# A router in a two-layer perceiver: its tables loaded earlier, layer-norm moments of all rows taken first, and a new order of norms, transposes and logits

### What is the reference?

```python
def _layernorm(x, axis=-1, eps=1e-05):
    m = jnp.mean(x, axis=axis, keepdims=True)
    v = jnp.var(x, axis=axis, keepdims=True)
    return (x - m) / jnp.sqrt(v + eps)

def _L0_ffn_ref(x, router_w, router_b, weights1, bias1, weights2, bias2):
    ...
    x_flat = x.reshape(-1, d)
    n = x_flat.shape[0]
    logits = x_flat @ router_w.T + router_b
    routed_idx = jnp.argmax(logits, axis=-1)

    def expert_mlp(w1, b1, w2, b2):
        h = jax.nn.relu(x_flat @ w1 + b1)
        return jax.nn.relu(h @ w2 + b2)
    y_all = jax.vmap(expert_mlp)(weights1, bias1, weights2, bias2)
    out_flat = y_all[routed_idx, jnp.arange(n)]
    return out_flat.reshape(b, k, d)
...
    x = x + _L0_xattn_ref(_layernorm(x, axis=-1), ctx_1024, ctx_1024, L0_xattn_Wq, ...)
    x = x + _L0_attn_ref(_layernorm(x, axis=-1), L0_attn_Wq, ...)
    x = x + _L0_ffn_ref(_layernorm(x, axis=-1), L0_ffn_router_w, L0_ffn_router_b, ...)
    x = x + _L1_xattn_ref(_layernorm(x, axis=-1), ctx_1024, ctx_1024, L1_xattn_Wq, ...)
    x = x + _L1_attn_ref(_layernorm(x, axis=-1), L1_attn_Wq, ...)
    x = x + _L1_ffn_ref(_layernorm(x, axis=-1), L1_ffn_gate_w, ...)
    return x
```

### Which lines change?

A new class places the router's tables, and the normed rows, in the part of a later stage's buffer that lies behind the key weights; the eight table loads are issued from the stage of the first attentions, right behind its own first loads. In the router, the moments of the 16 tiles are taken in three groups (tiles 0 to 3, 4 to 7, 8 to 15) ahead of all choices, each group with its own shift; ScalarE takes norm and copies of one pass in turn instead of the norm of the next pass ahead of the copies; TensorE takes the logits of a pass ahead of the transposes of the next one; the fill of the zeros tile comes behind the moments of the first group.

```diff
--- before.py
+++ after.py
@@ -222,7 +222,7 @@
-def small_attentions(nc, tag, X, g, dram, over_heads, layers, x_rest=None, slots=None):
+def small_attentions(nc, tag, X, g, dram, over_heads, layers, x_rest=None, slots=None, tables_of_next=None):
@@ -346,6 +346,8 @@
                                 sp.dma_start(*x_rest).then_inc(g["x_rest"], 16)
+                    if tables_of_next is not None:
+                        tables_of_next.begin(sp)
                     for ly in layers:
...
@@ -784,7 +786,30 @@
-def routed_ffn0(nc, tag, X, g, dram, nxt):
+class RouterTables:
+    def __init__(self, sem, region, dram):
+        a = Carve(region)
+        self.router, self.bias = a.sb("router_w", [P, KT, NE0]), a.sb("router_b", [P, NE0])
+        self.iota, self.before = a.sb("iota", [P, NE0]), a.sb("before", [P, P])
+        self.thresholds, self.pads = a.sb("thresholds", [P, TILES]), a.sb("pad_rows", [P, TILES0])
+        self.tile_no = a.sb("tile_no", [1, TILES0])
+        self.xn = a.sb("xn", [P, TILES, XE])
+        self.loaded = sem("tables_loaded")
+        self.loads = [(self.router[:, :, :], dram["ffn0_rT"].rearrange("(k p) n -> p k n", p=P)),
+                      (self.bias[:, :], dram["ffn0_rb"].partition_broadcast(P)),
+                      (self.iota[:, :], dram["iota32"]), (self.before[:, :], dram["before"]),
+                      (self.thresholds[:, :], dram["thresholds"]), (self.pads[:, :], dram["pad_rows"]),
+                      (self.tile_no[:, :], dram["tile_no0"]), (self.xn[:, :, D:XE], dram["row_no"].unsqueeze(2))]
+        self.all_loaded = 16 * len(self.loads)
+    def begin(self, sp):
+        for dst, src in self.loads:
+            sp.dma_start(dst, src).then_inc(self.loaded, 16)
+def routed_ffn0(nc, tag, X, g, dram, nxt, pre):
@@ -795,25 +820,20 @@
         ys = nc.dram_tensor("y_rows0", (1 + TOK + TILES0 * P, D), F32, kind="Internal").ap()
-        XN = sb("xn", [P, TILES, XE])
+        XN = pre.xn
         W0 = sb("w_experts", [P, NE0, FW])
...
         E32 = sb("tile_expert", [1, TILES0], U32)
-        PAD = sb("pad_rows", [P, TILES0])
+        PAD = pre.pads
         HT = [sb(f"hidden_t{i}", [H0 + 1, 2, P]) for i in range(2)]
-        s_w, s_zf, s_z, s_sc, s_one = (sem("router_loaded"), sem("slots_zeroed"), sem("zeros"), sem("rows_scattered"),
-                                       sem("ones_made"))
+        s_zf, s_z, s_sc, s_one = sem("slots_zeroed"), sem("zeros"), sem("rows_scattered"), sem("ones_made")
         s_w0 = sem("experts_loaded")
...
             a2 = Scope(nc, ctx2, tag + "r")
-            RW = a2.sb("router_w", [P, KT, NE0])
-            RB = a2.sb("router_b", [P, NE0])
-            IOTA = a2.sb("iota", [P, NE0])
-            TRI = a2.sb("before", [P, P])
+            RW, RB, IOTA, TRI, TH, TN = pre.router, pre.bias, pre.iota, pre.before, pre.thresholds, pre.tile_no
             ONE = a2.sb("ones", [P, P])
             ZR = a2.sb("zeros", [P, XE])
-            TH = a2.sb("thresholds", [P, TILES])
             XT = [a2.sb(f"xt{i}", [P, KT, CH]) for i in range(2)]
...
@@ -829,41 +849,36 @@
             EF = a2.sb("tile_expert_f", [1, TILES0])
-            TN = a2.sb("tile_no", [1, TILES0])
-            ln = layer_norm_buffers(a2)
-            ln["mhalf"] = g["mhalf"]
-            s = layer_norm_semaphores(a2, g)
+            ST = a2.sb("ln_stats", [P, TILES, 6])
+            MV = a2.sb("ln_mean_var", [P, TILES, 2])
+            VE, RS, NS = (a2.sb("ln_" + k, [P, TILES]) for k in ("var_eps", "rstd", "shift"))
+            EP, MH = a2.sb("eps", [P, TILES]), a2.sb("minus_half", [P, TILES])
+            s_c, s_ms, s_mv, s_ve, s_rs, s_nb, s_xn = (a2.sem(k) for k in (
+                "constants", "ln_stats", "ln_moments", "ln_var_eps", "ln_rstd", "ln_shift", "xn"))
+            GROUPS = ((0, TPC), (TPC, 2 * TPC), (2 * TPC, TILES))
             s_xt, s_xte, s_lg = a2.sem("x_transposed"), a2.sem("xt_ready"), a2.sem("logits")
...
             pC = [a2.ps(f"pC{i}", [P, 2, TPC, NE0]) for i in range(2)]
-            loads = [(RW[:, :, :], dram["ffn0_rT"].rearrange("(k p) n -> p k n", p=P)),
-                     (RB[:, :], dram["ffn0_rb"].partition_broadcast(P)),
-                     (IOTA[:, :], dram["iota32"]), (TRI[:, :], dram["before"]), (TH[:, :], dram["thresholds"]),
-                     (PAD[:, :], dram["pad_rows"]), (TN[:, :], dram["tile_no0"]), (XN[:, :, D:XE], dram["row_no"].unsqueeze(2))]
-            NLD = 16 * len(loads)
             with nc.Block() as block:
...
                 def _(sp):
-                    with nc.allow_non_contiguous_dma(reason="row numbers beside the rows"):
-                        for dst, src in loads:
-                            sp.dma_start(dst, src).then_inc(s_w, 16)
-                        sp.wait_ge(s_z, 1)
-                        sp.dma_start(xs.rearrange("(t p) d -> p t d", p=P),
-                                     ZR[:, :].unsqueeze(1).to_broadcast([P, TILES0, XE])).then_inc(s_zf, 16)
-                        for q in range(0, NE0, NE0 // 4):
-                            sp.dma_start(W0[:, q:q + NE0 // 4, :], dram["ffn0_w"][q:q + NE0 // 4].rearrange("e p n -> p e n")
-                                         ).then_inc(s_w0, 16)
-                        sp.dma_start(nxt.wk, nxt.wk_src).then_inc(nxt.wk_loaded, 16)
+                    sp.wait_ge(s_z, 1)
+                    sp.dma_start(xs.rearrange("(t p) d -> p t d", p=P),
+                                 ZR[:, :].unsqueeze(1).to_broadcast([P, TILES0, XE])).then_inc(s_zf, 16)
+                    for q in range(0, NE0, NE0 // 4):
+                        sp.dma_start(W0[:, q:q + NE0 // 4, :], dram["ffn0_w"][q:q + NE0 // 4].rearrange("e p n -> p e n")
+                                     ).then_inc(s_w0, 16)
+                    sp.dma_start(nxt.wk, nxt.wk_src).then_inc(nxt.wk_loaded, 16)
...
                         for t in range(TPC):
-                            pe.wait_ge(s["xn"], c * TPC + t + 1)
+                            pe.wait_ge(s_xn, c * TPC + t + 1)
                             for k in range(KT):
...
@@ -885,13 +900,13 @@
-                    pe.wait_ge(s_w, NLD)
+                    pe.wait_ge(pre.loaded, pre.all_loaded)
                     pe.wait_ge(s_one, 1)
...
                     for c in range(PASSES):
+                        logits(c)
                         if c + 1 < PASSES:
                             turn(c + 1)
-                        logits(c)
                         if c > 0:
...
@@ -930,25 +945,38 @@
+                    def moments(n):
+                        first, last = GROUPS[n]
+                        for t in range(first, last):
+                            nc.vector.bn_stats(ST[:, t, :], X[:, t, :]).then_inc(s_ms, 1)
+                        dve.wait_ge(s_ms, last)
+                        take_wait(nc, g)
+                        for t in range(first, last):
+                            nc.vector.bn_aggr(MV[:, t, :], ST[:, t, :]).then_inc(s_mv, 1)
+                    def shift(n):
+                        own = slice(*GROUPS[n])
+                        dve.wait_ge(s_rs, n + 1)
+                        nc.vector.scalar_tensor_tensor(out=NS[:, own], in0=MV[:, own, 0], scalar=-1.0, in1=RS[:, own],
+                                                       op0=ALU.mult, op1=ALU.mult).then_inc(s_nb, 1)
+                    moments(0)
                     nc.vector.memset(ZR[:, :], 0.0).then_inc(s_z, 1)
                     nc.vector.memset(ONE[:, :], 1.0).then_inc(s_one, 1)
+                    shift(0)
+                    moments(1)
                     nc.vector.memset(CP[:, 0, :], 0.0)
...
                     step(nc.vector.memset(TB[:, 0, 0:1], 0.0))
-                    layer_norm_dve(nc, dve, X, 0, s, ln)
-                    dve.wait_ge(s_w, NLD)
+                    shift(1)
+                    moments(2)
+                    dve.wait_ge(pre.loaded, pre.all_loaded)
+                    shift(2)
                     for c in range(PASSES):
-                        if c + 1 < PASSES:
-                            layer_norm_moments(nc, dve, X, c + 1, s, ln)
+                        route(c)
                         if c > 0:
-                            route(c - 1)
-                        if c + 1 < PASSES:
-                            layer_norm_shift(nc, dve, c + 1, s, ln)
-                        if c > 1:
-                            counted(c - 2)
-                    route(PASSES - 1)
-                    counted(PASSES - 2)
+                            counted(c - 1)
                     counted(PASSES - 1)
...
@@ -981,11 +1009,10 @@
-                        act.wait_ge(s["nb"], c + 1)
-                        for t in range(TPC):
-                            n = c * TPC + t
-                            nc.scalar.activation(XN[:, n, 0:D], X[:, n, :], ACT.Identity, bias=ln["nb"][:, t:t + 1],
-                                                 scale=ln["rs"][:, t:t + 1]).then_inc(s["xn"], 1)
```

(37 more changed lines are left out.)

### What does the profiler show before the change?

The page is one execution under the profiler, slowest core; times in us unless marked ns, Lnnn a source line. Parts: engine busy times, 40 slices in busy tenths (PEclk is TensorE's granted clock), DMA queues, the critical chain, the costliest instruction groups (busy, mean ns, idle before and its releaser), DMA issues. The chain is left out here.

```text
span 1825.8 us, 35955 instructions
## 1 busy us (share of the span) xinstructions
PE 1556.2 (85%) x12206; PEld 1146.3 (63%) x12207; DVE 939.9 (51%) x2566; ACT 753.6 (41%) x1668; POOL 602.5 (33%) x589
## 2 busy tenths in 40 slices
PE   6998751857999999999999997885559999999997
PEld 3665541746878787888888886454426555555554
DVE  2678733445767676666757574476512222222222
ACT  4665320335666666666666664542211111111111
POOL 3567413553515242424333332443611111111111
PEclk9999955888999999999999999897579999999999
DMA  4000075742303121212122221941951111111111
GB/s 126 26 3 3 2 175 189 238 147 68 93 30 88 34 81 43 73 43 72 49 66 57 58 60 32 342 166 69 402 214 24 21 23 23 21 23 20 23 23 12
DMA packets 118825, 148.91 MB, mean 82 GB/s; under 512 B 18754, under 2 KB 106947, under 8 KB 116675
## 3 DMA queue, kind: packets, MB, share of 16 engines
q1 hardware_dynamic: 108498, 129.74, 23.0%
q0 software_dynamic: 10224, 17.78, 4.3%
HBM read 99.88 MB, written 47.61 MB: 81 GB/s over the span
## 5 line engine op out<-in xcount | busy, mean ns | idle before, releaser
L1309 PE MATMUL L1x_pS<-L1x_ctx_t_parts,L1x_queries_to_context 128*128 128x258 f32 x1536 | 212.3, 288 | 13.2 <-DVE L1x_probs L1542 12.2
L1309 PEld LDWEIGHTS L1x_pS<-L1x_ctx_t_parts,L1x_queries_to_context 128*128 128x128 f32 x1536 | 197.6, 191 | 19.3 <-DVE L1x_probs L1542 8.5
L1309 PE MATMUL L1x_pM<-L1x_qt_parts,L1x_ctx_parts 128*128 128x512 f32 x768 | 196.5, 404 | 14.1 <-DVE L1x_qt_parts L1531 12.6
L1650 POOL TENSOR_TENSOR L1x_ctx_t_parts<-L1x_ctx_t,L1x_ctx_t_parts 128x514 fp32r<-128x514 f32 x64 | 76.7, 1199 | 389.1 <-ACT L1x_ctx_t_parts L1608 389.1
L2142 POOL DMA_INDIRECT out<-L1fe_y,L1fe_rows x39 | 60.7, 1556 | 427.8 <-DVE L1fe_y L2190 416.9
L2124 ACT ACTIVATE all_x<-L1fe_pG 128x512 f32<-128x512 f32 x78 | 46.6, 597 | 336.5 <-PE L1fe_pG L2071 336.5
L1309 PEld LDWEIGHTS L1x_pM<-L1x_qt_parts,L1x_ctx_parts 128*128 128x128 f32 x768 | 140.2, 188 | 54.5 <-DVE L1x_qt_parts L1531 17.5
L1621 ACT ACTIVATE L1x_pS<-L1x_pS,L1x_neg_max 128x257 f32<-128x257 f32 x256 | 114.8, 449 | 100.8 <-DVE L1x_neg_max L1524 94.9
L2094 PE MATMUL L1fe_pY<-L1f_w_experts,all_x 128*128 x624 | 144.9, 385 | 9.3 <-ACT all_x L2132 9.2
L2071 PE MATMUL L1fe_pG<-L1f_w_experts,all_x 128*128 x312 | 148.6, 599 | 1.2 <-DVE all_x L2152 1.2
L2071 PE MATMUL L1fe_pU<-L1f_w_experts,all_x 128*128 x312 | 149.2, 601 | 0.1
(11 more groups left out here) (255 smaller groups left out, 2924.2 us busy)
## 6 DMA issues: line engine op xcount, KB each, us to landing
x_slots<-L_zeros SPq DMA_DIRECT2D x1, 20800.0 KB, 56.0
L1x_ctx_t<-in_ctxT SPq DMA_DIRECT2D x64, 257.0 KB
L1x_ctx<-in_ctx SPq DMA_DIRECT2D x64, 256.0 KB
L1f_w_experts<-in_ffn_gu SPq DMA_DIRECT2D x8, 2048.0 KB, 15.1
L1x_ctx_last_rows<-in_ctx_last SPq DMA_DIRECT2D x64, 128.0 KB, 3.1
L1f_w_experts<-in_ffn_d SPq DMA_DIRECT2D x8, 1024.0 KB, 15.2
x_slots<-L0fr_zeros SPq DMA_DIRECT2D x1, 6168.0 KB, 28.3
L0fe_xs<-x_slots SPq DMA_DIRECT2D x24, 257.0 KB, 4.4
```

The lines of the kernel that those rows point to most:

```text
L1309: mm = nc.tensor.matmul(out, lhs(x), rhs(y), start=(first and n == 0), stop=(last and n == len(PARTS) - 1))
L1650: nc.gpsimd.tensor_tensor(CTr[:, i, 1, :, 0:SK], CT[:, :, :], CTr[:, i, 0, :, 0:SK].bitcast(F32), ALU.subtract).then_inc(s_ctl, 1)
```

### What were the times without the change?

| | us |
|---|---|
| median of three runs | 1831.16 |
| lowest, highest | 1820.9, 1831.56 |
| profiled execution, own time | 1827.62 |
| span of the profiled execution | 1825.8 |
| router stretch in the trace, first issue to first scatter | 240.19 to 291.38 |

### Did it help?

New time over old: 0.9929, so faster.

The changed kernel took 1814.05 us (median of 8 runs, 1806.22 to 1818.29), the kernel before 1827.78 us (median of 8 runs, 1820.9 to 1831.71). The ratio is 0.9929 with a 95% interval of 0.9904 to 0.9954: faster by 0.7%, about 13 us.

The account below looks back on a forecast made before the run. The prediction took waits in the serial router, no engine, as the limit; about 6.7 us to the first logits and 2.4 us in the steps made 9 us of 1831, so 1822 us, 8 in 10 between 1812 and 1829.

Parts of the forecast that it names:

- a serial stretch: Router of the first feed-forward: nothing can be scattered until all rows' slots are known, so what it loses the kernel loses.
- First term: Router start: tables already there and moments ahead of the fills bring first logits from 253.50 to near 246.8, about 6.7 us.
- Second term: Router passes: with all norms ready early, three steps from logits to logits take 20.7 us instead of 23.1, about 2.4 us.
- the lost overlap of the last pass: Router's last step: the new order gives up the overlap by which logits at 276.59 followed those at 272.16 by 4.43 us.
- The sum: Gain in the router before the first scatter: 9 us of 1831, nearly all of it on the path.
- a busier TensorE: Router: TensorE with less idle time might regain its clock from 0.50 inside the stretch, some microseconds more.
- The way to a slower kernel: Earlier scatter waits out expert and key weight loads on the DMA engines; table loads hold up first attentions: 1835 us.

### Why was the prediction right?

The main cause of the gain is that the moments (mean and variance of each row) and shifts of all passes are taken ahead of the choices (the finding of each row's expert), so that no norm waits for VectorE to get through the choices of another pass. Done with the tables loaded in the router and the order of TensorE and ScalarE left as they were (only VectorE's small fills moved behind the first moments), this cut the stretch from the router's start to the first scatter from 51.05 to 40.72 us and the kernel to 0.9956 of its time (0.9941 to 0.9972). The whole change cut the stretch to 38.01 us and the kernel to 0.9929 (0.9904 to 0.9954). These intervals overlap: what the rest of the change adds, 2.7 us of stretch, is read from the traces.

**That the router is a serial stretch, whose loss the kernel loses: right.** In a second profile of the changed kernel the stretch was 13.1 us shorter and the span 13.3 us; what lies before and behind differed by 0.5 and 0.7 us.

**First term, 6.7 us up to the first logits: 5.68.** The time from VectorE's first router instruction to the first logits went from 13.17 to 7.49 us. The forecast put the first norm 3.4 us into the router (240.33 to 243.7), and it came after 3.51 us (244.08 to 247.59). The step that was mis-sized is the next one, 3.1 us from norm to logits: it was the distance of two rows of the kernel before that belong to different passes, the norm of the third pass at 259.75 and the logits of the second at 262.83. From the first norm to the first logits of the same pass, with transposes and copies between them, the changed kernel took 3.98 us (247.59 to 251.57), 0.9 of the missing 1.0.

The term was one sum for three things, and runs that add one at a time, in this order, part it: tables loaded earlier, 1.77 (13.17 to 11.40 with that alone); moments ahead, on top of it, 1.45 (to 9.95; VectorE's fills, which took the 1.23 us from 240.33 to 241.56 before its first moments, now lie behind them); logits ahead of the next pass's transposes, 2.46 (to 7.49). Other orders part it otherwise: put on top of the moments with the old order of TensorE and ScalarE, the early tables brought the first logits 0.25 us forward and the stretch nothing (40.72 and 40.74 us); with the new order they brought 2.54 us and, with the clock, 6.63 us of the stretch. The row that the term began with, 8.56 us of idle TensorE ended by a small DMA, is no price of that DMA: most of the idle time was the way through moments, root, shift and norm, which the tables' wait lay over. With the tables alone moved, the kernel was 0.9988 of before (0.9971 to 1.0004).

**Second term, 2.4 us in the steps from logits to logits: 3.45 at the same clock.** Before, ScalarE's norm waited up to 6.31 us for a shift that stood behind the choices in VectorE's program, and the logits stood 9.33 us apart. The trace shows it: GpSimd had the third pass's reciprocal root ready at 253.86, but VectorE waited 5.03 us for the first pass's logits, took up their choices at 257.15, and only at 259.56 the shift, which took 0.15 us. With the new order at a clock of 0.50 throughout (the table loads put back into the router) the three steps were 6.54, 6.55 and 6.55: 19.64 us, where 20.7 was forecast and 23.09 was measured before. The forecast made a pass of 6.9 us from logits 3.62, transposes 2.0, copies 1.1 and gaps. Measured, the transposes began 3.43 us behind the start of the logits and took 1.95, the copies took 1.07, and there were next to no gaps.

**The new order of TensorE and ScalarE (a pass's logits ahead of the next pass's transposes, its copies ahead of the next norm) was taken as a part of the gain; by itself it is not.** With the moments and tables as changed and the old order kept, the stretch was 40.74 us at 0.50; the new order would by estimate take 42.0 at that clock (7.49 to the first logits, three steps of 6.55, 14.9 to the scatter). With the tables loaded in the router in both, the new order took 44.64 us and the old one 40.72. By these traces the new order pays only where the clock rises with it. The forecast did name the lost overlap of the last pass.

**The sum: 9.1 us forecast, 5.68 + 3.45 = 9.1 measured at 0.50, 13.04 in all.** Two errors of about a microsecond cancelled, which is luck. The forecast of 1822 us counted from 1831.16, the median of three runs of the kernel before; over eight runs it is 1827.78, so of the 8 us between 1822 and 1814.05 some 3.4 are the start and 4.6 the gain. The other 3.9 us of the stretch are the clock, which the forecast named and left out of the sum: in both profiles of the changed kernel it rose from 0.50 to 1.00 in the third pass, the last step fell from 6.55 to 4.10 and 4.04 us, and the way from the last logits to the scatter from about 14.9 to 13.33, since the last logits are in it (1.97 us instead of 3.62). The forecast tied it to a busier TensorE; that was the author's estimate, and no run shows it to be the cause. In the 16 us from its first transposes on, TensorE was busy 9.94 us before the change, and 13.67 and 13.63 us in the two profiles of the changed kernel, where the clock rose from 0.50 at the end of that time; with idle time filled by needless transposes the clock rose a pass earlier and the stretch was 34.87 us. But with the tables back in the router TensorE was busy 13.59 of those 16 us, and in the old order 14.34, with 9.81 and 9.87 of 10 us in the windows from 250 to 270, and both stayed at 0.50. So the rise came in both profiles of the changed kernel, but why it comes is open, and the other orders have one profile each.

**The way to a slower kernel, scatter against weight loads and table loads against attentions: neither came.** The issue of the eight table loads took 4.0 us in the kernel before (240.19 to 244.23). The scatter's transfers landed 3.2 us after their issue (median) instead of 2.6, but GpSimd issued them 1.27 us apart before and after, and the expert stage's first load of the scattered rows was issued 24.8 us behind the first scatter in both kernels (291.38 to 316.21, and 282.09 to 306.85). The zero fill landed at 273.3, 8.8 us ahead of the first scatter. VectorE's first router instruction came at 238 to 244 us with the tables early (five profiles) and at 238 to 241 with them late (three): no delay that stands out from the scatter of the profiles, and where it came latest the attentions had a window at a clock of 0.91 (60 to 80 us).

### What carries over to other kernels?

Where an engine's program alternates between a short instruction that others wait for and a long chain that nobody waits for yet, take the short ones of all passes first if they depend on nothing later; here that was 10.3 of 13.0 us. An idle row names only the wait that ended last: before pricing it, follow what else was under way in that time, since the 8.56 us here held less than 2 us of the DMA it named. Before the distance of two rows is taken for the way of one pass, check that both belong to it. When a stretch on the path runs at a low clock, price its work at both levels (here the logits of a pass took 3.62 us at 0.50 and 1.97 at 1.00) and give the difference as a term with a chance of its own.

### What was not expected of the hardware?

- At a granted clock of 0.50, TensorE stayed there through 20 us of work with hardly a gap (250 to 270 us, busy 9.81 and 9.87 of 10 us, in the old order with the tables early), while the changed kernel, with a gap of about 1.16 us in each of its first passes, was raised to 1.00 some 16 us after its first transposes (248.33 to between 264 and 266), in two profiles of two. With the moments ahead and all else in the old order it was raised by 250, 16 transposes after their start at 244.85, and back at 0.50 by 252.
- The changed order of work with the table loads put back into the router, and so with its first logits 2.5 us later in the stage, was not raised at all in its one profile (0.50 in every window from 246 to 280 us). Its stretch was 6.6 us longer (44.64 against 38.01), and the intervals of the two kernels lie apart (0.9960 to 0.9990, and 0.9904 to 0.9954). That the delay is what kept the clock low is not shown.
